# Bisected top-k thresholds: one-step updates, scaled marks, ternary weights rounded to int16 and clipped on VectorE

**Trace summary.** The page is one execution under the profiler, slowest core; times in us unless marked ns, Lnnn a source line. Parts: engine busy times, 40 slices in busy tenths (PEclk is TensorE's granted clock), DMA queues, the critical chain, the costliest instruction groups (busy, mean ns, idle before and its releaser), DMA issues.

```text
span 1750.5 us, 27859 instructions
## 1 busy us (share of the span) xinstructions
PE 1668.9 (95%) x9694; PEld 1170.3 (67%) x9744; DVE 1516.2 (87%) x2982; ACT 993.7 (57%) x1774; POOL 808.7 (46%) x856
## 2 busy tenths in 40 slices
PE   8798899999988899999999899999999999999999
PEld 5576766666655666666675577787787788774443
DVE  7988989999998899999999877777777778878885
ACT  5678778868987122111212666566566666646664
POOL 3000023121220578666666776676676676666110
PEclk9999999999998999999999999999999999999999
DMA  8665116524753233323333532322322322233444
GB/s 313 239 207 185 38 61 157 124 71 114 171 151 107 60 96 92 91 67 80 86 79 92 164 91 76 92 67 77 98 67 76 85 67 74 54 105 89 92 89 107
DMA packets 157915, 186.05 MB, mean 106 GB/s; under 512 B 85584, under 2 KB 112464, under 8 KB 154576
## 3 DMA queue, kind: packets, MB, share of 16 engines
q1 hardware_dynamic: 146016, 153.00, 31.9%
q10 hardware_dynamic: 11760, 31.27, 6.0%
HBM read 110.83 MB, written 37.75 MB: 85 GB/s over the span
## 4 chain that ended last, share of the span: by engine, by line
PE 59%; DVE 8%; issue 1%; ACT 1%; POOL 1%; DMA 0%; SPq 0%; ACTq 0%; DVEq 0%
PE ps L2498 6%; PE ps L2487 5%; PE ps L2054 4%; PE ps L2556 4%; PE ps L2603 3%; PE ps L2605 3%; PE ps L2604 3%; PE ps L2558 3%; PE ps L2557 3%; PE ps L1618 3%; PE ps L1636 3%; PE ps L2009 3%; PE ps L1610 3%; PE ps L2011 2%; PE ps L2010 2%; PE ps L2032 2%
## 5 line engine op out<-in xcount | busy, mean ns | idle before, releaser
L2526 POOL TENSOR_SCALAR E<-E,ri 128x512 f32<-128x512 f32 x256 | 397.0, 1569 | 186.9 <-DVE ri L2521 186.9
L2296 POOL TENSOR_TENSOR R<-R,R 128x512 f32<-128x512 f32 x128 | 162.5, 1292 | 145.6 <-DVE R L2237 145.6
L2507 ACT ACTIVATE E<-ps,nm 128x512 f32<-128x512 f32 x256 | 175.3, 691 | 79.6 <-DVE nm L2514 79.6
L2621 ACT ACTIVATE TH<-ps 128x512 fp32r<-128x512 f32 x256 | 140.1, 601 | 135.1 <-PE ps L2498 135.1
L2672 DVE TENSOR_TENSOR TL<-ps,TH 128x512 fp32r<-128x512 f32 x256 | 165.3, 685 | 27.1 <-ACT TH L2621 25.7
L2116 ACT ACTIVATE KH<-ps 128x512 fp32r<-128x512 f32 x64 | 38.3, 598 | 243.1 <-PE ps L2034 233.6
L2514 DVE TENSOR_REDUCE nm<-ps 128x1 f32<-128x512 f32 x256 | 162.3, 678 | 8.3 <-PE ps L2487 8.3
L1552 POOL TENSOR_SCALAR sc<-sc,gs 128x1 f32<-128x1 f32 x32 | 15.0, 469 | 309.3 <-DVE sc L1421 309.3
L2498 PE MATMUL ps<-CST,E 128*128 128x128 f32 x1024 | 134.2, 273 | 3.3 <-POOL E L2526 1.7
L2498 PEld LDWEIGHTS ps<-CST,E 128*128 128x128 f32 x1024 | 118.9, 140 | 24.2 <-POOL E L2526 4.7
L1412 DVE SCALAR_TENSOR_TENSOR U<-fTH,sc,ps 128x512 f32<-128x512 f32 x128 | 95.0, 744 | 25.7 <-PE ps L1618 19.0
(11 more groups left out here) (268 smaller groups left out, 4514.5 us busy)
## 6 DMA issues: line engine op xcount, KB each, us to landing
wr<-in_wff SPq DMA_DIRECT2D x24, 1024.0 KB, 5.6
aw<-in_wff ACTq DMA_DIRECT2D x40, 512.0 KB, 4.2
scratch<-QS SPq DMA_DIRECT2D x128, 128.0 KB, 2.4
KS<-KP SPq DMA_DIRECT2D x64, 256.0 KB, 3.6
QR<-scratch SPq DMA_DIRECT2D x64, 256.0 KB, 3.3
keys<-KST SPq DMA_DIRECT2D x32, 256.0 KB, 3.0
KR<-keys SPq DMA_DIRECT2D x30, 256.0 KB, 3.8
wscr<-awb ACTq DMA_DIRECT2D x24, 256.0 KB, 2.8
```

The costliest lines, as they stand in the source:

```text
L2296: e.tensor_tensor(Q.r1[:, z, c, :], Q.r1[:, z, c, :], ask_r2(Q, n)[:, c, :], ALU.add).then_inc(S_["radd"].sem, 1)
L2507: e.activation(A.e[:, x % EB, :], K.PS[x % 4][:], ACT.Exp, bias=A.nm[:, c], accum_out=A.sm[:, c]).then_inc(S_["exp"].sem, 1)
L2526: e.tensor_scalar(A.e[:, x % EB, :], A.e[:, x % EB, :], A.ri[:, x % 8:x % 8 + 1], None, ALU.mult).then_inc(K.S["pl"].sem, 1)
```

**Starting point.**

| What | Value |
| --- | --- |
| median time | 1751.81 us |
| profiled execution: its own time / span | 1752.41 us / 1750.5 us |
| PE busy | 1668.9 us (95%) |
| DVE busy | 1516.2 us (87%) |
| ACT busy | 993.7 us (57%) |
| 60 to 100 us: PE / DVE / ACT busy | 34.15 / 38.22 / 26.98 us of 40 |
| 100 to 140 us: PE / DVE / ACT busy | 36.64 / 34.46 / 34.23 us of 40 |
| 180 to 220 us: PE / DVE / ACT busy | 35.56 / 36.72 / 30.09 us of 40 |
| 220 to 260 us: PE / DVE / ACT busy | 39.37 / 34.02 / 29.54 us of 40 |

**Computes.**

```python
def _L0_xattn_ref(h, adj_raw, Wq, Wk, gamma_raw):
    ...
    sim = jnp.einsum('bhnd,bhmd->bnm', Q, K) / (jnp.sqrt(jnp.float32(d)) * H)
    k = max(1, int(n * TOP_K_RATIO))
    topk_vals = jax.lax.top_k(sim, k)[0]
    threshold = topk_vals[:, :, -1:]
    sparse_mask = (sim >= threshold).astype(sim.dtype)
    A_learned = jax.nn.sigmoid(sim) * sparse_mask
    A_learned = (A_learned + jnp.swapaxes(A_learned, -1, -2)) * 0.5
    gamma = jax.nn.sigmoid(gamma_raw)
    return (1.0 - gamma) * adj_raw + gamma * A_learned
...
def weight_quant(w):
    scale = jnp.clip(jnp.mean(jnp.abs(w)), EPS)
    q = jnp.clip(jnp.round(w / scale), -1.0, 1.0) * scale
    return w + jax.lax.stop_gradient(q - w)
...
    x = x + jnp.tanh(g_xattn[0]) * _L0_xattn_ref(ctx_512, _layernorm(x, axis=-1), ...)
    x = x + jnp.tanh(g_ffn[0]) * _L0_ffn_ref(_layernorm(x, axis=-1), ...)
```

**Change tried.** Thresholds are kept divided by the step of their bisection, so an update is one instruction on the count and a base made ahead. A mark multiplies the key by a constant before it compares. The counts are taken behind all marks of the next event, not before its last mark. Group 0 runs four events alone instead of six, and no event is left for the feed-forward. ScalarE makes five of the eight coarse keys of a group. ScalarE rounds scaled weights to 16-bit integers in one pass, and VectorE clips these to -1, 0 and 1. The tiles marked on VectorE are five or six of eight instead of six or seven, and the row statistics and spreads move to other events.

```diff
-SLACK = 0.625
+SLACK = 0.75
...
-LEAD = 6
+LEAD = 4
...
+def step(it):
+
+    return REACH * 0.5 ** (it % COARSE)
...
+BY_SCALAR = 3
+LEAST = 5
+
+
+SCALED = [15 + 5 * i // 2 for i in range(NW)]
 
 
 def on_vector(k):
 
-    return LEAST + 1 if 2 < k < 46 and k % 3 or k in (LATE - 1, LATE) else LEAST
+    return LEAST if SCALED[0] <= k < SCALED[-1] and k % 2 else LEAST + 1
...
-ROWS = (1, 3, 6, 7, 8, 9, 10, 11)
-
-
-SECOND = {0: (10, 11), 2: (12, 13), 3: (14, 15)}
+ROWS = (4, 5, 6, 7, 8, 9, 10, 11)
+
+
+SECOND = {0: (12, 13), 1: (14, 15)}
+
+
+SPREAD = {0: (8, 9), 1: (10, 11), 2: (12, 13), 3: (14, 15)}
 
 
 def key_on_vector(k):
-    return on_vector(k) == LEAST
+    return k % 3 == 0
...
+def rounded(F, i):
+
+    return F.ring[i % 3][:].bitcast(I16)[:, 0:2048]
...
-        w.wait_ge(S_[f"ma{g}"], it + 1)
+        w.wait_ge(S_[f"ma{g}"], it + 2)
...
+    products(3)
+    similar(range(10, 12))
     keep_warm(e, K, PS[6], 8)
...
-    def weight(k):
...
-            e.activation(F.ring[i % 3][:], F.ring[i % 3][:], ACT.Identity, bias=K.magic[:], scale=F.winv[:, i // 4:i // 4 + 1]).then_inc(S_["wsc"].sem, 1)
...
-            e.activation(wtile(K, i), r.rearrange("p (a n) -> p a n", a=4) if i >= 8 else r, ACT.Sign, bias=K.nmagic[:]).then_inc(S_["wq"].sem, 1)
...
+    def size(i):
+
+        w.wait_ge(S_[f"d_wf{i % 3}"], 16 * (i // 3 + 1))
+        e.activation(F.ring[i % 3][:], F.ring[i % 3][:], ACT.Abs, accum_out=F.wsum[:, i:i + 1]).then_inc(S_["wabs"].sem, 1)
+
+    def scaled(i):
+
+        w.wait_ge(S_[f"d_wf{i % 3}"], 16 * (4 + i // 3 + 1))
+        w.wait_ge(S_["winv"], 1)
+        e.activation(rounded(F, i), F.ring[i % 3][:], ACT.Copy, scale=F.winv[:, i // 4:i // 4 + 1]).then_inc(S_["wsc"].sem, 1)
...
+    def keys(g):
+
+        for t in range(8 * g + 7, 8 * g + BY_SCALAR - 1, -1):
+            w.wait_ge(S_[f"mid{g}"], 1)
+            w.wait_ge(S_["krot"], 4 if g else 0)
+            m = e.activation(key(F, t, 0), F.sim[:, t, :], ACT.Identity, bias=F.shift[:, t:t + 1], scale=F.dense[:, 0, t:t + 1])
+        m.then_inc(S_[f"ma{g}"].sem, 1)
+
     def marks(k):
         g, it = EVENTS[k]
+        if it == 0:
+            keys(g)
+            w.wait_ge(S_[f"ma{g}"], 1)
         for t in range(8 * g + on_vector(k), 8 * g + 8):
             w.wait_ge(S_[f"mid{g}"], it + 1)
-            m = e.activation(F.marks[:, t, :], key(F, t, it), ACT.Sign, bias=F.mid[:, t:t + 1], scale=-1.0)
+            m = e.activation(F.marks[:, t, :], key(F, t, it), ACT.Sign, bias=F.mid[:, t:t + 1], scale=-0.5 / step(it))
...
+        if k < NW:
+            size(k)
+        if k in SCALED:
+            scaled(SCALED.index(k))
...
-    marks(LATE + 4)
...
+        dc.inc(e.memset(F.mid[:, c], -0.25 / REACH))
+        dc.inc(e.memset(F.base[:, c], -0.5 / REACH - 0.5))
...
+        dc.inc(e.tensor_scalar(F.dense[:, 0, c], F.cb[:, c], REACH / 1.105, None, ALU.mult))
         w.wait_ge(dc.sem, dc.n)
-        dc.inc(e.tensor_scalar(F.unit[:, c], F.sd[:, c], 1.105 / REACH, None, ALU.mult))
-        dc.inc(e.scalar_tensor_tensor(F.center[:, c], F.sd[:, c], 0.445, F.smv[:, c, 0], ALU.mult, ALU.add))
+        dc.inc(e.reciprocal(F.unit[:, c], F.dense[:, 0, c]))
+        dc.inc(e.tensor_scalar(F.dense[:, 1, c], F.dense[:, 0, c], REACH / SLACK, None, ALU.mult))
...
+        e.scalar_tensor_tensor(F.shift[:, c], F.center[:, c], -1.0, F.dense[:, 0, c], ALU.mult, ALU.mult).then_inc(S_[f"mid{g}"].sem, 1)
+        w.wait_ge(S_["krot"], 4 if g else 0)
+        for t in range(8 * g, 8 * g + BY_SCALAR):
+            dc.inc(e.tensor_scalar(key(F, t, 0), F.sim[:, t, :], F.center[:, t:t + 1], F.dense[:, 0, t:t + 1], ALU.subtract, ALU.mult))
...
-        for t in (7, 6, 5, 4, 3, 2, 1, 0):
-            t += 8 * g
-            m = e.tensor_scalar(key(F, t, COARSE * fine), F.sim[:, t, :], F.center[:, t:t + 1], F.dense[:, fine, t:t + 1], ALU.subtract, ALU.mult)
...
+    def refine(g):
+
+        c = slice(8 * g, 8 * g + 8)
+        w.wait_ge(dc.sem, dc.n)
+        dc.inc(e.tensor_tensor(F.cb[:, c], F.mid[:, c], F.unit[:, c], ALU.mult))
+        w.wait_ge(dc.sem, dc.n)
+        dc.inc(e.tensor_tensor(F.center[:, c], F.center[:, c], F.cb[:, c], ALU.add))
+        dc.inc(e.memset(F.mid[:, c], -0.25 / REACH))
+        dc.inc(e.memset(F.base[:, c], -0.5 / REACH - 0.5))
+        w.wait_ge(dc.sem, dc.n)
+        for t in range(8 * g + 7, 8 * g - 1, -1):
+            m = e.tensor_scalar(key(F, t, COARSE), F.sim[:, t, :], F.center[:, t:t + 1], F.dense[:, 1, t:t + 1], ALU.subtract, ALU.mult)
...
+    def ternary(i):
+
+        r = rounded(F, i)
+        w.wait_ge(S_["wsc"], i + 1)
+        if i >= 8:
+            w.wait_ge(S_["kmm"], 32)
+            for j in range(4):
+                w.wait_ge(S_[f"d_st{j}"], 128)
+        w.wait_ge(S_["ma0"], COARSE + 1 if i in (6, 7) else 0)
+        e.tensor_scalar(wtile(K, i), r.rearrange("p (a n) -> p a n", a=4) if i >= 8 else r, -1.0, 1.0, ALU.max, ALU.min).then_inc(S_["wq"].sem, 1)
...
-            if held and t == 8 * g + on_vector(k) - 1:
-                count(*held)
-            m = e.tensor_scalar(F.marks[:, t, :], key(F, t, it), F.mid[:, t:t + 1], None, ALU.is_lt)
+            if t == 8 * g + 1 and it % COARSE:
+                dc.inc(e.tensor_scalar(F.base[:, c], F.mid[:, c], 2.0, -0.5, ALU.mult, ALU.add))
+            if it == 0 and t % 8 >= BY_SCALAR:
+                w.wait_ge(S_[f"ma{g}"], 1)
+            m = e.tensor_scalar(F.marks[:, t, :], key(F, t, it), 0.5 / step(it), F.mid[:, t:t + 1], ALU.mult, ALU.is_lt)
...
-        dc.inc(e.tensor_scalar(F.cb[:, c], F.cnt[:, c], 0.0, 1.0 if it == BISECT - 1 else 0.5, ALU.is_le, ALU.subtract))
-        w.wait_ge(dc.sem, dc.n)
-        m = e.scalar_tensor_tensor(F.mid[:, c], F.cb[:, c], half, F.mid[:, c], ALU.mult, ALU.add)
+        m = e.scalar_tensor_tensor(F.mid[:, c], F.cnt[:, c], 0.0, F.base[:, c], ALU.is_le, ALU.add)
...
-        mark(k, held)
+        mark(k)
         if held:
+            count(*held)
             halve(*held)
             held = None
+        if k - 2 in SCALED:
+            ternary(SCALED.index(k - 2))
...
+        for t in SPREAD.get(k, ()):
             spread(t)
-        if k == 5:
-            w.wait_ge(S_["krot"], 4)
+        if k == LEAD - 1:
             bounds(1)
...
-    mark(LATE + 4)
...
-    halved(LATE + 4)
...
-    mark(LATE + 5)
...
-    halved(LATE + 5)
```

More of the change, by code:

```diff
@@ L170 @@
 TAKEN.update({"hk": ("qk", 8), "kh": ("qke", 8), "kl": ("sim", 16), "big": ("sime", 16), "rmul": ("md0", BISECT), "rope": ("md1", BISECT),
-              "radd": ("ma0", BISECT), "qr": ("ma1", BISECT), "qh": ("total0", BISECT), "ql": ("total1", BISECT)})
+              "radd": ("ma0", BISECT + 1), "qr": ("ma1", BISECT + 1), "qh": ("total0", BISECT), "ql": ("total1", BISECT)})
 for k in range(2):
@@ L239, in __init__ @@
         self.unit = M.tile([128, NT], F32, "unit")
+        self.shift = M.tile([128, NT], F32, "shift")
+        self.base = M.tile([128, NT], F32, "base")
         self.dense = M.tile([128, 2, NT], F32, "dense")
@@ L291 @@
 LATE = len(EVENTS) - LEAD
-LEAST = 6
+BY_SCALAR = 3
+LEAST = 5
+SCALED = [15 + 5 * i // 2 for i in range(NW)]
 def on_vector(k):
-    return LEAST + 1 if 2 < k < 46 and k % 3 or k in (LATE - 1, LATE) else LEAST
+    return LEAST if SCALED[0] <= k < SCALED[-1] and k % 2 else LEAST + 1
 KEYS_FROM = 4
@@ L318, in keys_out @@
     return keys_made(k - 2)
-ROWS = (1, 3, 6, 7, 8, 9, 10, 11)
-SECOND = {0: (10, 11), 2: (12, 13), 3: (14, 15)}
+ROWS = (4, 5, 6, 7, 8, 9, 10, 11)
+SECOND = {0: (12, 13), 1: (14, 15)}
+SPREAD = {0: (8, 9), 1: (10, 11), 2: (12, 13), 3: (14, 15)}
 def key_on_vector(k):
-    return on_vector(k) == LEAST
+    return k % 3 == 0
 def rings_at(k):
[L334 to L338, removed]
+    return [i for i in range(3, 2 * NW) if k == (i - 3 if i < NW else NW - 1 if i < NW + 3 else SCALED[i - NW - 3] + 2)]
 def wtile(K, i):
@@ L459, in front_tensor @@
         similar(SECOND.get(k, ()))
-        if k == 1:
-            products(3)
         for i in keys_made(k):
@@ L475, in front_tensor @@
             symmetric(2 * (k - LATE), 2 * (k - LATE) + 1)
-    total(LATE + 4)
     feed0_rows(e, w, K, F0, 0)
@@ L480, in front_tensor @@
     feed0_rows(e, w, K, F0, 1)
-    total(LATE + 5)
     feed0_numbers(e, w, K, F0, 0)
@@ L598, in front_scalar @@
         similarity(t)
-    n = 0
     for k in range(LATE + 4):
@@ L606, in front_scalar @@
             e.activation(F.kst[:, i % 4], PS[2 + i % 4][:], ACT.Copy).then_inc(S_["kev"].sem, 1)
+        if k == 0:
+            similarity(10)
+            similarity(11)
+            keep(3)
         for t in SECOND.get(k - 1, ()):
             similarity(t)
[L609 to L613, removed]
+        if k < NW:
+            size(k)
+        if k in SCALED:
+            scaled(SCALED.index(k))
         late = k - LATE
@@ L627, in front_scalar @@
     sigmoid(14)
-    marks(LATE + 5)
     back(6)
@@ L704, in bounds @@
         c = slice(8 * g, 8 * g + 8)
+        dc.inc(e.memset(F.mid[:, c], -0.25 / REACH))
```

(39 more changed lines are left out.)

**After the run.** Change in run time: -0.2%.

The kernel after takes 1749.2 us (median of 20 runs, 1745.2 to 1751.68) against 1752.02 us of the kernel before, measured beside it: a ratio of 0.998, 95% interval 0.9973 to 0.9988. That is 2.8 us less by the medians; 8 us were forecast. The profiled execution has a span of 1747.8 us against 1750.5 us.

A forecast was written before the change was run, and what follows sets the result against it. It took VectorE's threshold events and TensorE's counts to bound the first attention, TensorE what follows. Terms -10.6 - 1.4 + 8 - 4 = -8 us gave 1743.8 us, range 1736 to 1751.

The forecast's parts named there:

- alternating stage: First attention, where both groups' threshold events alternate: 132.9 us for 40 events before, forecast to grow by 8 us.
- the price of the regrouping: First attention: four events alone save 10.6 us; four more alternating add 10.7, row statistics 3.4; feed-forward 4 less.
- the saving per alternating event: Alternating events: lighter VectorE work takes about 0.5 us from each of 44, 22 us, with 3 us given back.
- the lead that should have lasted: Behind the first attention: what follows is bound by TensorE, so the 8 us shift should last.
- the clips: Alternating events: twelve clips of 128x2048 go to VectorE at 1.1 us each, adding 13.4 us.
- from the first masks to the feed-forward: Following feed-forward: two events of the second group leave it, 2.1 us of busy TensorE each, 4 us less.
- The start: Before the second group's first marks: four events alone save 10.6 us, ScalarE's five keys 1.4 us for both groups.
- the feared loss of pace: VectorE's marks, multiplied before comparing: strongest slower risk, 0.2 us more for each of some 290, about 1800 us.

**Why the prediction was wrong.**

The forecast was faster by 8 us, to 1743.8; the kernel takes 1749.2, 2.8 us under the kernel before. An event is one bisection of one group of tiles; in the alternating stage the events of the two groups take turns. The main cause is the regrouping of the events, four ahead of the second group instead of six and none left for the feed-forward: the forecast made it nearly neutral, and it takes back most of what the cheaper events bring. With six events ahead and the rest of the change kept, the kernel took 1741.58 us (0.9943 of the kernel before, against 0.998 for the full change): about 10 us gained without the regrouping, 7.6 of them lost to it. The steps that failed are the price of the regrouping, the saving per alternating event, and the lead that should have lasted; a miss at the clips happened to cancel the second.

Terms of the sum, measured in the two traces:

| Term | Forecast, us | Measured, us |
| --- | --- | --- |
| to the second group's first marks | -12.0 | -13.65 |
| alternating stage (second group's first marks to first masks) | +8 | +10.86 |
| from the first masks to the feed-forward | -4 | -1.34 |
| behind the start of the feed-forward | 0 | +1.4 |
| sum | -8 | -2.7 |

**The start** came out near its total, partly by luck. The first marks start 2.38 us earlier, the four events alone take 19.40 us instead of 28.20 for six, and the second group's start takes 3.26 us instead of 5.73. So the events save 8.8 us where 10.6 were forecast, and the two starts 4.85 where 1.4 were.

**The clips**, twelve passes over 128x2048 weights on VectorE, were overpriced. The marks' pace gave 1.1 us for each; the trace of the kernel after gives 0.69, and 0.60 from start to start, 6.2 us less for all twelve. The Trainium skill, "VectorE: DVE Perf Modes", section on the perf-mode tier table, gives 693 ns for a `tensor_scalar` of 2048 bf16 elements in SBUF; the trace has 688 ns for the same count from int16 to bf16. Marks with the added multiplication keep the 347 ns that they had before, so the feared loss of pace did not occur. Group of the kernel before, 0 to 320 us:

```profile
L739 DVE TENSOR_SCALAR marks<-KEYd,mid 128x512 bf16<-128x512 int16 x170 | 48.6, 347 | 0.6
```

**The saving per alternating event** failed most inside the stage. The forecast took 0.5 us from each of 44 and gave 3 us back where TensorE's products for the second attention's keys (key products) stand between the counts: 19 us. With six events ahead the stage has 40 events, as before, and takes 127.12 us: 132.88 + 7.2 (twelve clips of 0.60) - 127.12 = 13.0 us. The saving is real where no key products stand between the counts: 2.19 us an event instead of 2.66 to 2.67. With the old update in two instructions and the old place of the count put back, these events return to 2.66 us; the stage takes 147.23 us instead of 143.74 and the kernel 1754.35 us. The saving is absent where key products stand: a turn with TensorE's 33 additions and one key product takes 2.75 or 2.76 us, in the kernel before and after alike. The forecast had seen this and made it far too small. The 20 events between the twelfth count and the 32nd, two of them with finer keys, took 152.82 - 85.63 = 67.2 us before and 149.21 - 80.64 = 68.6 us after. These are counts of the kernel after in VectorE's timeline, three of this stretch and the two at its ends:

```profile
80.64 0.27 DVE L771 TENSOR_REDUCE cnt<-ps 128x8 f32<-128x128 f32 x1
...
86.58 0.29 DVE L771 TENSOR_REDUCE cnt<-ps 128x8 f32<-128x128 f32 x1 [0.77 <-PE ps L440]
...
89.34 0.29 DVE L771 TENSOR_REDUCE cnt<-ps 128x8 f32<-128x128 f32 x1 [0.49 <-PE ps L440]
...
92.09 0.29 DVE L771 TENSOR_REDUCE cnt<-ps 128x8 f32<-128x128 f32 x1
...
149.21 0.29 DVE L771 TENSOR_REDUCE cnt<-ps 128x8 f32<-128x128 f32 x1 [0.85 <-PE ps L440]
```

and those of the kernel before:

```profile
85.63 0.28 DVE L745 TENSOR_REDUCE cnt<-ps 128x8 f32<-128x128 f32 x1
...
92.03 0.29 DVE L745 TENSOR_REDUCE cnt<-ps 128x8 f32<-128x128 f32 x1 [0.66 <-PE ps L433]
...
94.79 0.29 DVE L745 TENSOR_REDUCE cnt<-ps 128x8 f32<-128x128 f32 x1 [0.22 <-PE ps L433]
...
152.82 0.28 DVE L745 TENSOR_REDUCE cnt<-ps 128x8 f32<-128x128 f32 x1
```

VectorE waits for the additions (0.77 and 0.49 us after); a lighter VectorE waits longer. But TensorE is not the only limit there: with the key products cut from 512 columns to 16 the stage fell by only 2.4 us, as TensorE then waited 31.5 us for VectorE's marks instead of 19.7, and 7.2 us for ScalarE's instead of 2.1. VectorE has the clips there, and ScalarE marks a third tile in every other event. The forecast left ScalarE out of the sum, as an engine that waits anyway; in the stage it is busy 120.32 of 143.74 us, before 102.68 of 132.88.

**The regrouping** was priced at -10.6 at the start, +10.7 and +3.4 in the stage and -4 in the feed-forward, about -0.5 us. Measured against the kernel with six events ahead it is -11.1 at the start, +16.6 in the stage and -0.7 in the feed-forward: in all 4.8 us lost by then, 8.0 at the end of the trace. Two terms were off. The two events among the feed-forward's instructions were taken at TensorE's 2.1 us each, and removing them gained 0.7 us. Part of that is the clock: in the feed-forward's first tile, from 214 to 219 us, the kernel after is granted 0.66 and the one with six ahead 1.00; against the kernel after with its gaps filled (below), which has 1.00 there too, the two events cost 1.8 us. And the stage grew by 2.5 us more than priced. The growth beyond the added events, 3.6 us, lies around the finer keys, where the clock differs too: behind the second change the kernel with six ahead is granted 1.00 from 144 to 152 us, the kernel after 0.57 from 143 to 147.

How much of the regrouping's cost is the events' own time and how much the clock is not separated: filling TensorE's gaps with four events ahead brings the feed-forward as far forward (5.05 us) as six events ahead do (4.77), and no run has both. At the same mean granted clock of 0.991, runs with four ahead took 1745.94 to 1748.18 us and runs with six ahead 1741.58 and 1742.93.

**The clock** had no term. TensorE idles while VectorE makes a group's finer keys, halfway through its bisections, and behind that gap it is granted half its clock, 1.2 of 2.4 GHz; this is the timeline of TensorE in the kernel after:

```profile
117.17 0.29 PE L437 MATMUL ps<-less,identb 128*128 128x128 bf16 x1 [3.19 <-DVE marks L765]
117.25 3.62 PE L440 MATMUL ps<-marks,identb 128*128 128x128 bf16 x32
120.66 2.02 PE L474 MATMUL ps<-KVT,WKR 128*128 128x512 f32 x2
```

and with 18 matmuls of no use put into the gap, which stand in the trace as 36:

```profile
110.31 4.18 PE L406 MATMUL ps<-onesf 128*128 128x128 f32 x36
...
117.14 1.95 PE L440 MATMUL ps<-marks,identb 128*128 128x128 bf16 x32
118.93 1.08 PE L474 MATMUL ps<-KVT,WKR 128*128 128x512 f32 x2
```

The 32 additions take 3.62 us instead of 1.95. With this gap, the second one like it and the gaps at the feed-forward's first tile filled, the kernel after takes 1743.06 us, and its feed-forward starts 5.05 us earlier, 4.3 of them by the filling: 3.3 at the finer keys, 1.0 at the feed-forward's first tile. The Trainium skill, "TensorE: Matmul & The Clock Gate", part 1, says that the throttled state is the default and that activity releases it; the granted clock of 0.57 behind the gap and of 1.00 once it is filled agree. But the kernel before has the half clock behind its finer keys too: filling its two gaps gave 3.3 us by the start of its feed-forward (1750.89 us, 0.9992, interval 0.9982 to 1.0001). Only the gap at the feed-forward's first tile is the change's own. So the clock explains about 1.0 of the 3.9 us that the lead at the feed-forward fell short; the half clock behind the finer keys is a loss that both kernels carry.

**The step "the shift should last"** missed by 1.4 us: the lead of 4.13 us in the feed-forward ends as 2.7. It falls mostly at two places, around 560 and 960 us, where TensorE has stretches at half clock in both kernels: from 540 to 580 us the kernel after is granted 0.92 and the kernel before 0.96, around 960 us both are granted 0.96. Over the 20 runs of the kernel after the time goes with the mean granted clock, from 1745.2 us at 0.993 to 1751.68 us at 0.987. The kernel with six events ahead gains its further 3 us over the kernel after at the same two places, where its granted clock is higher: 0.96 against 0.92 from 540 to 580 us, 1.00 against 0.96 from 940 to 980. Why it keeps its clock there stays open.

**What to carry to other kernels.**

Work has no one price. Two events among the waits of the feed-forward's chain of dependent steps cost 0.7 to 1.8 us there together, and 2.6 us each at the end of a stage where engines take turns; TensorE's work time of 2.1 us was the price in neither place. Before taking time off one engine's share of a turn, read which wait ends last in each kind of turn and which would be last next: here 20 of 44 events got no shorter on average, first because of TensorE's additions and key products, then because of the marks of two other engines. Look at the granted clock behind every stretch in which one engine makes all others wait; the 4.3 us that a few matmuls of no use brought here were more than the change itself.

**What was not expected of the hardware.**

Taking work off TensorE did not speed up the whole: with the key products cut from 512 columns to 16, so that most of those keys are not made, the kernel after took 1749.56 us against 1749.2. TensorE was busy 19.8 us less in the alternating stage, which fell by 2.4. The half clock only moved: the cut kernel was granted 0.66 of the full clock on average from 98 to 103 us, where the uncut kernel had all of it from 96 to 102 us, and both had 0.94 in the mean of the stage. Adding 51 matmuls of no use to the uncut kernel made it 6 us faster.
